# A two-layer latent transformer on one core: value and query products woven into the starts of three attentions

## The diff under test

Of eight value products of the self-attention all, of eight query products of the cross-attention four (those of the upper half of the rows), and of eight value products of the wide attention six are issued in the attend block, between the score tiles of the first four tiles; the first step of the loops is written out. The attend blocks lose their fillers. The transposed rows (`HT`, in two halves for the narrow attentions) and the weights that these products read stay on the right side of the memory, and `comp` has two slots instead of three. The cross-attention's lower half of keys is still spread by ScalarE, the upper by VectorE. Its values are made in rounds 8 to 10 of the feed-forward and lie in the room of that layer's first weights. The wide attention's mask is a matmul into the score bank (`bad` by `heads`) instead of an addition on VectorE, and its values are copied by ScalarE. The loads of output weights and of the feed-forward's first weights wait for values.

```diff
@@ narrow_projections
+                if cross:
+                    ORDER = [(m, 0) for m in range(CHUNKS)]
                     def norm(t, spare=None):
-                        if cross:
-                            value(t)
                         ln_tensor(pe, use, LN_RING, [t], split=split_norms.index(use), spare=spare)
...
                         if cross:
-                            latent_keys(n)
-                    if not cross:
-                        for t in range(NT):
-                            value(t)
+                            for c in ((0,), (), (1,), (2, 3))[m]:
+                                latent_keys(c, 0)
+                                latent_keys(c, 1)
...
+                    def move_keys(m):
+                        dve.wait_ge(kd_clear, m + 1)
+                        dve.wait_ge(lat_k_done, 2 * m + 2)
+                        for h in range(GH):
+                            lo = h * HD
+                            last = dve.tensor_copy(kd[lo:lo + HD, m, B // 2:B, h * S:(h + 1) * S],
+                                                   PS[lo:lo + HD, LAT_RING[1], :].rearrange("p (b s) -> p b s", s=S))
+                        last.then_inc(k_moved, 1)
@@ narrow_attend
+                    if not cross:
+                        sp.wait_ge(v_done, NT // 2)
                     sp.dma_start(wo_raw[:, :, :], dram["wo1x" if cross else "wo0a"]).then_inc(o_in, 16)
...
+                        sp.wait_ge(v_done, NT)
                         sp.dma_start(flat_pieces(w1), ternary[0].rearrange("n p k -> p n k")).then_inc(w1_in, 16)
...
-                    def wait_busy(t):
-                        keep_busy(pe, SPARE_BANK, (40 if cross else 28) if t == 0 else 3)
-                    in_steps((3, score), (0, wait_busy), (0, value), (-1, output))
+                    if cross:
+                        for t in range(NT // 2):
+                            score(t)
+                            late_query(t)
+                        pe.wait_ge(q_copied, DC)
+                        value(0)
+                        in_steps((3, score), (0, value), (-1, output), first=1)
+                    else:
+                        for what in ("s0", "v0", "s1", "v1", "v2", "s2", "v3", "v4", "s3", "v5", "v6", "v7"):
+                            if what[0] == "s":
+                                score(int(what[1]))
+                            else:
+                                rows_value(int(what[1]))
+                        pe.wait_ge(v_copied, NT)
+                        value(0)
+                        in_steps((3, score), (0, value), (-1, output), first=1)
...
+                    # VectorE, self-attention
+                        maxima(0)
+                        add_value(0)
+                        maxima(1)
+                        sums(0)
+                        add_value(1)
+                        turn(0)
+                        sums(1)
+                        add_value(2)
+                        maxima(2)
+                        turn(1)
+                        add_value(3)
+                        sums(2)
+                        add_value(4)
+                        maxima(3)
+                        for t in range(5, NT):
+                            add_value(t)
+                        low(0)
+                    in_steps((1, turn), (-2, residual), (3, maxima), (0, low), (2, sums), first=1)
@@ wide_attend
+                        pe.matmul(PS[:, SCORE_RING[t % 2], :], bad[:, :, :].rearrange("q b k -> q (b k)"),
+                                  heads[:, :, :].rearrange("q h k -> q (h k)"), start=True, stop=False)
...
-                            keep_busy(pe, out_bank(1, 3), 22)
...
+                    for what in ("s0", "v2", "s1", "v3", "v4", "s2", "v5", "s3", "v6", "v7"):
...
-                        dve.tensor_tensor(v_, v_, masks[:, 2, :].unsqueeze(1).broadcast_to([P, H, S]), ALU.add
-                                          ).then_inc(mask_done, 1)
@@ biased_feed_forward
+                BESIDE = {NT: (0, 1, 2, 3), NT + 1: (4, 5, 6), NT + 2: (7,)}
+                    def value(t):
+                        if t == 0:
+                            pe.wait_ge(kv_in, 32)
+                            pe.wait_ge(gelu_done, 2 * NT)
+                        if t >= 4:
+                            pe.wait_ge(v_copied, t - 3)
+                        pe.matmul(PS[:, t % 4, :], lat[:, t * P:(t + 1) * P], wkv[:, D:2 * D], start=True, stop=True
+                                  ).then_inc(v_done, 1)
...
+                        for t in BESIDE.get(i, ()):
+                            value(t)
                         if tile_in(i - 2):
```

More of the change, by code:

```diff
@@ L224, in ln_vector, with tile_of @@
                     low(t)
+        def tile_of(rows, t):
+            if isinstance(rows, tuple):
+                k = t % (NT // 2)
+                return rows[t // (NT // 2)][:, :, k * P:(k + 1) * P]
+            return rows[:, :, t * P:(t + 1) * P]
         def low_part(dve, use, banks, HT, HT_low, weights):
@@ L1216, in _, with latent_keys @@
                 def _(pe):
[L1217 to L1220, removed]
-                        if cross:
[L1222 to L1232, removed]
                     def norm(t, spare=None):
-                        if cross:
-                            value(t)
                         ln_tensor(pe, use, LN_RING, [t], split=split_norms.index(use), spare=spare)
[L1239 to L1243, removed]
+                    def latent_keys(c, j):
+                        if c >= 1:
+                            pe.wait_ge(k_moved if j else k_copied, c)
+                        pe.matmul(PS[:, LAT_RING[j], :], wkv[:, c * P:(c + 1) * P],
                                   lat[:, j * HALF:(j + 1) * HALF], start=True, stop=True).then_inc(lat_k_done, 1)
@@ L1248, in _ @@
                     for n, (m, j) in enumerate(ORDER):
+                        if n == 2:
+                            for t in LATE:
+                                norm(t)
                         if j == 0:
@@ L1292, in _ @@
                         act.wait_ge(w_in, 16)
+                    else:
+                        split(2)
+                        split(3)
                     for n, (m, j) in enumerate(ORDER):
@@ L1337, in _, with narrow_attend @@
                                               ).then_inc(wv_low_done, 1)
[L1338 to L1343, removed]
         RB = 65
-        def narrow_attend(name, use, scale, masked, cross, ahead, kd, qT, v):
+        def narrow_attend(name, use, scale, masked, cross, ahead, kd, qT, v, rest):
             stack = ExitStack()
@@ L1359, in narrow_attend @@
                 aT_low = sb(name + "_aT_low", [P, 2, DC, P], F32R, stack=stack)
-                wo_raw = sb(name + "_wo_raw", [P, DC, D], stack=stack)
-                wo = sb(name + "_wo", [P, DC, D], F32R, stack=stack)
-                wo_low = sb(name + "_wo_low", [P, DC, D], F32R, stack=stack)
+                wo_low = sb(name + "_wo_low", [P, DC, D], F32R, stack=stack, side="right")
+                wo = sb(name + "_wo", [P, DC, D], F32R, stack=stack, side="right")
+                wo_raw = cross[0] if cross else sb(name + "_wo_raw", [P, DC, D], stack=stack, side="right")
+                q_done, q_copied = sem(name + "_q_done"), sem(name + "_q_late")
+                v_done, v_copied = sem(name + "_v_rows"), sem(name + "_v_added")
+                if cross:
+                    HT, HT_low, w, w_low = rest
+                else:
+                    HT, HT_low, wv, wv_low, bv, bv_in = rest
                 o_in = sem(name + "_o_in")
@@ L1388, in per_row, with v_bank, in_steps @@
                     return ap.unsqueeze(1).broadcast_to([P, H, S])
-                def in_steps(*parts):
-                    for n in range(-3, NT + 2):
+                def v_bank(t):
+                    return 2 + t % 6
+                def in_steps(*parts, first=-3):
+                    for n in range(first, NT + 2):
                         for ahead, part in parts:
@@ L1418, in norm @@
                                            per_slot(small[:, t % 3, :]), ALU.mult).then_inc(norm_done, 1)
-                    for j in range(3):
+                    for j in range(COMP):
                         pool.tensor_copy(slots(comp[:, j, :]), per_row(masks[:, masked, :])).then_inc(filled, 1)
@@ L1497, in exp, with split_output, spread_all @@
                             act.activation(b1_parts[:, :], b1_raw, ACT.Copy).then_inc(b1_high, 1)
-                    act.wait_ge(o_in, 16)
-                    act.activation(wo[:, :, :], wo_raw[:, :, :], ACT.Copy).then_inc(wo_high_done, 1)
+                    def split_output():
+                        act.wait_ge(o_in, 16)
+                        if cross:
+                            act.wait_ge(q_done, DC)
+                        act.activation(wo[:, :, :], wo_raw[:, :, :], ACT.Copy).then_inc(wo_high_done, 1)
+                    def spread_all(t):
```

(156 more changed lines are left out.)

129 lines of the change are left out of this document (70 added, 59 removed).

## The program it belongs to

```python
def _L0_attn_ref(x, Wqkv, bqkv, Wo, bo):                # 16 heads of 32
    kqv = (x @ Wqkv + bqkv).reshape(b, s, 3, 16, 32)
    q, k, v = kqv[:, :, 0], kqv[:, :, 1], kqv[:, :, 2]
    scores = jnp.einsum('bsnh,btnh->bnst', k, q) / math.sqrt(32)
    scores = jnp.triu(scores) + -10000.0 * jnp.tril(ones, k=-1)
    attn = jax.nn.softmax(scores, axis=2)
    out = jnp.einsum('bnkq,bknh->bqnh', attn, v)
    return out.reshape(b, s, 512) @ Wo + bo

def _L0_ffn_ref(x, w1, b1, gamma, beta, w2, b2):        # bitlinear: 8-bit rows, ternary weights
    h = jax.nn.gelu(bitlinear(x, w1, b1), approximate=False)
    return bitlinear(layernorm(h, gamma, beta), w2, b2)

def _L1_xattn_ref(q, latent_kv, Wq, Wkv_expand, Wout):  # 16 heads of 32, causal
    qp = q @ Wq.T
    k, v = jnp.split(latent_kv @ Wkv_expand.T, 2, axis=-1)
    ... softmax(qh kh / sqrt(32), causal) vh ...
    return out @ Wout.T

def _L1_attn_ref(hidden_states, w_q, w_k, w_v, w_o):    # 16 heads of 128, 4 key/value heads, rope, causal
    ... softmax((q k) / sqrt(128) + bias) v ...
    return out @ w_o

x = x + _L0_xattn_ref(_layernorm(x), ctx_512, ...)
x = x + _L0_attn_ref(_layernorm(x), ...)
x = x + _L0_ffn_ref(_layernorm(x), ...)
x = x + _L1_xattn_ref(_layernorm(x), ctx_512, ...)
x = x + _L1_attn_ref(_layernorm(x), ...)
x = x + _L1_ffn_ref(_layernorm(x), ...)
```

## Where the time went without the edit

| what | before |
|---|---|
| time, median of 3 (lowest to highest) | 1280.76 us (1280.38 to 1287.3) |
| profiled execution: own time, span | 1277.44 us, 1275.7 us |
| granted TensorE clock, mean | 0.982 of full speed |
| TensorE (PE) busy | 1167.8 us (92%) |
| VectorE (DVE) busy | 816.6 us (64%) |
| ScalarE (ACT) busy | 666.4 us (52%) |
| GpSimd (POOL) busy | 499.3 us (39%) |
| DMA | 92.69 MB, mean 73 GB/s |

### One profiled run, no edit

One profiled execution on the slowest core, in us unless ns is written; L12 is line 12 of the kernel. 1 busy time (PEld: TensorE's weight loads), 2 busy tenths in 40 slices (PEclk: granted clock), 3 DMA queues, 4 the chain that ended last, 5 costly groups with the idle time before them and its releaser, 6 DMA issues. The chain is left out here.

```text
span 1275.7 us, 17845 instructions
## 1 busy us (share of the span) xinstructions
PE 1167.8 (92%) x6575; PEld 845.6 (66%) x6575; DVE 816.6 (64%) x1418; ACT 666.4 (52%) x1237; POOL 499.3 (39%) x519
## 2 busy tenths in 40 slices
PE   5899999889999999999887896998899998799898
PEld 4566666567777588778664554676788875488654
DVE  5666666658888547523576895437575537757686
ACT  2565655457777521280464884656365516721263
POOL 0777677656552002170543262434155524102100
PEclk9999999989999999999999898999999999999999
DMA  3434434251100036210305000010111103026201
GB/s 123 144 111 135 123 109 132 61 194 34 30 26 5 31 129 220 95 37 1 117 2 206 1 1 1 1 35 1 68 42 50 42 1 133 1 99 214 83 1 67
DMA packets 40292, 92.69 MB, mean 73 GB/s; under 512 B 3853, under 2 KB 18509, under 8 KB 37197
## 3 DMA queue, kind: packets, MB, share of 16 engines
q1 hardware_dynamic: 40206, 91.55, 21.3%
HBM read 83.14 MB, written 8.39 MB: 72 GB/s over the span
## 5 line engine op out<-in xcount | busy, mean ns | idle before, releaser
L637 POOL TENSOR_TENSOR roped<-roped,turned 128x512 f32<-128x512 f32 x92 | 118.4, 1309 | 59.6 <-DVE turned L565 55.0
L183 POOL TENSOR_SCALAR veps<-meanvar 128x1 f32<-128x1 f32 (+1 forms) x42 | 28.6, 682 | 268.6 <-DVE meanvar L178 267.9
L138 PE MATMUL PS<-ident 128*128 128x128 f32 x484 | 66.2, 290 | 10.5 <-DMA ident<-in_ident 4.8
L791 ACT ACTIVATE probs<-PS,nmax 128x257 f32<-128x257 f32 x128 | 59.1, 475 | 29.7 <-DVE nmax L832 29.7
L565 DVE TENSOR_TENSOR roped<-PS,rope_q_sb 128x512 f32<-128x512 f32 x96 | 65.4, 684 | 12.0 <-PE PS L146 11.6
L138 PEld LDWEIGHTS PS<-ident 128*128 128x128 f32 x484 | 61.9, 204 | 16.1 <-issue 7.2
L144 PE MATMUL PS<-wa_HT,wa_wqk 128*128 128x512 f32 x160 | 62.5, 391 | 2.1 <-DVE wa_HT_low L231 1.6
L739 PE MATMUL PS<-kT,BIG 128*128 128x257 f32 x256 | 62.7, 389 | 0.5 <-ACT kT L809 0.5
L145 PE MATMUL PS<-wa_HT_low,wa_wqk 128*128 128x512 f32 x160 | 62.3, 389 | 0.0
L146 PE MATMUL PS<-wa_HT,wa_wqk_low 128*128 128x512 f32 x160 | 62.3, 389 | 0.0
L1689 POOL TENSOR_TENSOR BIG<-BIG,wa_turned 128x512 f32<-128x512 f32 x32 | 46.7, 1459 | 39.6 <-DVE wa_turned L1711 39.6
(11 more groups left out here) (298 smaller groups left out, 3362.2 us busy)
## 6 DMA issues: line engine op xcount, KB each, us to landing
piece<-in_ffw SPq DMA_DIRECT2D x32, 512.0 KB, 3.8
wo<-in_ffw SPq DMA_DIRECT2D x8, 1024.0 KB, 6.9
wa_wo<-in_ffw SPq DMA_DIRECT2D x8, 1024.0 KB, 5.0
f_w<-ternary SPq DMA_DIRECT2D x3, 2048.0 KB, 11.4
wa_raw<-in_wqk SPq DMA_DIRECT2D x20, 256.0 KB, 2.6
wq_raw<-in_wq SPq DMA_DIRECT2D x16, 256.0 KB, 4.2
kv<-in_ctx SPq DMA_DIRECT2D x32, 128.0 KB, 2.2
wo<-in_wo SPq DMA_DIRECT2D x1, 4096.0 KB, 18.0
```

The lines of the kernel that those rows point to most:

```text
L138: pe.matmul(PS[:, bank, 0:P], ident[:, :], ident[:, :], start=True, stop=True)
L637: return pool.tensor_tensor(kept, kept, turned[:, m, half(j)], ALU.add)
L791: act.activation(probs[:, b % 2, g, 0:L], PS[:, g, 0:L], ACT.Exp, bias=nmax[:, b % 2, g:g + 1], accum_out=rsum[:, b % 2, g:g + 1]).then_in ...
```

## Forecast, written ahead of the run

TensorE was taken as the bound while it has products, then waiting through each attention's start. Gains of 13 + 14 + 16 = 43 us, taken as 40 for in-order queues, gave 1241 us, range 1228 to 1257.

## On the chip

The kernel now needs 3.0% less time.

| what | before | changed |
|---|---|---|
| time, median (lowest to highest) | 1280.76 us (1280.38 to 1287.3) | 1245.41 us (1241.01 to 1246.42) |
| ratio of the means (1282.8 and 1244.3 us) | | 0.9699, 95% interval 0.9664 to 0.9735 |
| profiled span | 1275.7 us | 1244.6 us |
| granted TensorE clock, mean | 0.982 | 0.977 |
| TensorE busy, instructions | 1167.8 us, 6575 | 1149.1 us, 6319 |

A forecast was written before the change was run, and what follows sets the result against it.

The forecast's parts named there:

- the overlap: At each attention's start, independent products fill TensorE's waits while the first tile goes through softmax; basis of the 43 us sum.
- Self-attention's start: Eight value products laid beside the first tiles' softmax: about 32 us instead of 45.8, 13 us less.
- Wide attention: Two value products ahead, six woven: start 11 us shorter; with 3 us from the mask in the steps, 14 us.
- the mask addition taken off VectorE: Wide attention's steps: 691 ns a tile goes, about 3 us over the five steps that VectorE bounds.
- Cross-attention: Four query products move into the start, value products leave the norm rounds: 51 + 22 us become about 55, 18 us less.
- its reserve of 3 us for in-order queues: VectorE's and ScalarE's in-order queues eat some of the 43 us sum, so 40 us were taken.
- Feed-forward: Cross-attention's eight value products move to its last rounds, TensorE idle 8.4 of 28 us there; 2 us charged.
- The way to the other side: Without fillers TensorE's clock falls through all attention steps, matmuls take twice as long: 1300 us; chance of slower 0.04.

The follow-up runs named there:

- unwoven kernel: The changed kernel with all moved products of each attend block issued, and their results copied, ahead of the four score tiles: 1273.27 us, ratio to before 0.9937.

## Looking back

### Why the prediction was right, and which term was mis-sized

The forecast was 1241 us (1228 to 1257), faster; the kernel took 1245.41 us, from 1280.76. Below, the start of an attention runs from its last projection to its first output product (in the wide attention to its first value product on probabilities), and its steps are the rest of its attend block; stages are read from one trace of each kernel, between the same events. The clock is what TensorE was granted, 1.00 being full speed (2.4 GHz) and 0.50 its lower level (1.2 GHz).

**The main cause is the overlap, as forecast.** At the start of each attention the first tile goes through softmax on four engines one after the other, and TensorE has nothing of that attention to do but a few score tiles. The change puts independent products into that time. With the same products issued ahead of the score tiles instead of between them, and all else as changed, the kernel took 1273.27 us: 26.3 us of the gain by stage hang on the order alone. Without it the wait for the first spread probabilities, up to 5.7 us at a time, came back in the self-attention, whose start went from 32.1 to 43.6 us; it had been 43.3 before the change. The fillers of the kernel before had only covered that wait: with them taken out, its self-attention's start took 43.8 us with TensorE idle for 12.7.

**Self-attention's start, forecast 13 us: 11.2 measured.** Adding the eight value products and four score tiles to some 26 us of TensorE work, and taking that and not the softmax chain as the bound, was the right reading: the start came to 32.1 us, as forecast, with TensorE busy for 30.2 of them. The length before was not 45.8 us, as taken, but 43.3: the window that was read ended 2.9 us past the first output product.

**Wide attention, forecast 11 us in the start and 3 in the steps: 5.0 and 6.0 measured.** The start came to 29.7 us, as the forecast's sum has it, but it fell from 34.7 us and not from the 40 taken; here the window that was read ended 5 us past the first value product on probabilities. The steps fell from 42.0 to 36.0 us. The forecast gave 3 us there to the mask addition taken off VectorE, as 691 ns for each of five steps. With the addition put back the steps took 2.6 us more, but the start 1.4 us less, since there the mask matmuls lengthen the engine that bounds it. The net is 1.2 us. The forecast priced what left VectorE and not what arrived on TensorE. Another 2.5 us of the steps go with the order of the products: with them issued first the steps took 38.5 us.

**Cross-attention, forecast 18 us up to the first output product: 7.6 measured.** This is the mis-sized term. From the feed-forward's last down product to the first output product it took 17.4 + 57.1 = 74.5 us before and 12.4 + 54.5 = 66.9 after, where about 55 were forecast. The forecast took TensorE as the bound of this stretch too, and it is not: TensorE is busy for 51.4 of the 66.9 us and idle for 15.5. In the kernel before without its fillers it was busy for 55.2 and idle for 19.4, so the change took only 3.9 us of idle time away. In the norm rounds, which the value products left, 5.0 us were gained. Projections and start together gave 2.6 us: with the same products issued ahead of the score tiles they are 4.9 us slower than before (62.0 against 57.1 us), and weaving wins back 7.5. With half as many products between them, the projections cover less of what the other engines do. The third product waits 3.5 us for a copy of the first one's result, which VectorE makes behind the last tiles and two weight splits; then TensorE runs that product at a granted clock of 0.50, in 5.3 us instead of 2.7. Before the change the wait at this place was 2.2 us, and the product behind it ran at full clock. With the wait removed from the changed kernel the projections took 26.1 us instead of 30.9. At their end TensorE is busy for only 2.2 of 5.6 us, while the last two key chunks are copied out of shared banks. The forecast had no term for these waits or for the half clock; its reserve of 3 us for in-order queues was too small for this one place.

**Feed-forward, charged 2 us for eight value products: nothing seen.** It took 112.4 us against 113.5; in the traces with other edits 112.3 to 115.5. TensorE's busy time there rose by 2.7 us (from 93.4 to 96.1), so the products fell into waits.

**The way to the other side, 1300 us by a lower clock without fillers, didn't come.** Without fillers the kernel before took 1283.0 us against 1280.0 (ratio of the means 1.0013, 1.0000 to 1.0026), though the clock of one start fell from 0.92 to 0.66. In the changed kernel, which has none, the clock in the steps of the three attentions was 0.96, 0.91 and 1.00. With three fillers a tile put back into its narrow attentions' steps, the clock of the cross-attention's steps rose from 0.91 to 1.00, and they took 39.6 us against 39.7. In these traces a lower clock cost nothing where other engines bounded the stretch; it cost time where TensorE became the bound right after a wait, as in the cross-attention's third product.

**The sum came near partly by luck.** The parts were forecast at 43 us, of which 40 were taken. The stages that the forecast named gave 30.9 us: 11.2 and 5.0 in the two starts, 6.0 in the wide attention's steps, 7.6 in the cross-attention and 1.1 in the feed-forward. Another 6.1 came where it had put nothing: 2.7 in the self-attention's steps, 2.0 in the cross-attention's, 1.1 in the wide attention's norms (9.8 to 12.1 us in the traces of this study, so no more than scatter) and 0.3 behind it. Why the narrow attentions' steps are shorter is not shown; the cross-attention's took 39.7 us in the unwoven kernel too, and 39.6 with fillers, so neither the order nor the missing fillers account for its 2.0. By stage that makes 37.0; the timed gain is 35.4. The trace's own difference is 31.1 us, since the first sublayer, with the same instructions, took 5.9 us longer in that execution. Why its clock differs from one execution to the next stays open.

### What to carry to other kernels

A software pipeline's first tile pays the whole latency of its chain; products that depend on nothing in it belong between its first steps, in program order, and not ahead of them. Price such a move on both sides, between the same two events before and after: where the products left, ask what they had been covering, because in a stage that loses half of its matmuls the waits for copies and splits can grow (here from 2.2 to 3.5 us, and a product at half clock behind it). A granted clock below 1.00 in a stretch was worth chasing here only where TensorE bounded that stretch, and the cure was then to close the wait ahead of it.

### What the runs showed of the hardware that was not expected

A wait of 3.46 us was followed by a whole product at a clock of 0.50, which took 2.6 us longer than at full clock. That is nearly as much as the wait itself; with the wait gone the stage's clock was 1.00 and the stage 4.8 us shorter. The wait of 2.15 us at the same place in the kernel before cost nothing more than itself.

The first sublayer with its norms, the same instructions in one trace each of the seven kernels of this study, took 541.1 to 547.5 us. In the trace of the changed kernel the granted clock was 0.93 in the first 50 us and 0.86 from 250 to 300 us, in that of before 1.00 and 0.93. A difference of 5 us between two traces of this kernel says nothing until the stage that it lies in is known.
